# Rough steps of the second recurrence moved beside the second half of the shared experts

## What was changed

The 28 rough steps leave the leaky block and run in the items 35 to 62 of the second part, one step to an item, behind the item's first products. They use f16 inputs and a f16 copy of the input weights in place of the f32r ones, made beside the items, and add up in one PSUM bank (`acc`); the returned rows and all small products now share one bank in place of two. The leaky block starts with the 28 fine warm-up steps; its first input products are therefore fine ones. Its start values no longer need memsets of `h_hi`, `hd` and `ones16`, and the end of the second part no longer waits for its last store (the load of that chunk does).

```diff
@@ scan_layer
-        ones16 = sb("ones16", [2, CW], F16)
+        ones16 = sb("ones16", [2, CW], F16) if gate else ready["ones16"]
...
                 for i in range(CHUNKS // 2):
-                    c = (SKIP + 2 * i) % CHUNKS
+                    c = (SKIP - SKIP % 2 + 2 * i) % CHUNKS
                     if gate or c // 2 not in ready["loaded"]:
+                        if not gate:
+                            sp.wait_ge(*ready["stored"])
                         sp.dma_start(xs[:, c:c + 2], ...)
...
-                nc.gpsimd.memset(ones16[:], 2.0 ** 10).then_inc(zeroed, 1)
-                nc.gpsimd.memset(h_hi[:], 0.0).then_inc(zeroed, 1)
                 nc.gpsimd.memset(h_lo[:], 0.0).then_inc(zeroed, 1)
-                if leaky:
-                    nc.gpsimd.memset(hd[:], 0.0).then_inc(zeroed, 1)
...
@@ shared_part, end of the DMA queue's work
                 else:
-                    for b in range(2):
-                        sp.wait_ge(stored[b], 16 * (PART_GROUPS // 2))
                     sp.wait_ge(old_out, 16 * PART_GROUPS)
-                    sp.wait_ge(b_in, 48)
@@ shared_part, TensorE
                 def job(number, a, kind, j):
-                    out = px[number % 2]
-                    if number >= 2:
-                        pe.wait_ge(px_free[number % 2], number // 2)
+                    if number:
+                        pe.wait_ge(px_free, number)
...
+                def rough_step(s):
+                    if s == 0:
+                        pe.wait_ge(wr_hi_ready, 1)
+                        pe.wait_ge(b_in, 48)
+                        pe.wait_ge(hd_ready, 1)
+                    else:
+                        pe.wait_ge(hi_ready, s)
+                    pe.wait_ge(x16_ready, 2 * (s // 2) + 2)
+                    for m in range(KD):
+                        cols = slice(m * P, (m + 1) * P)
+                        for k in range(KD):
+                            nc.tensor.matmul(acc[:, m, :], scan["wx16"][:, k, cols], scan["x16"][s // 2 % 2][:, k, s % 2 * LANES:(s % 2 + 1) * LANES],
+                                             start=(m == 0 and k == 0), stop=False, skip_group_check=True)
+                    for m in range(KD):
+                        nc.tensor.matmul(acc[:, m, :], b2[:, m * P:(m + 1) * P], scan["ones16"][:, 0:LANES], start=False, stop=False, skip_group_check=True)
+                    for m in range(KD):
+                        for k in range(KD):
+                            mm = nc.tensor.matmul(acc[:, m, :], scan["wr_hi"][:, k, m * P:(m + 1) * P], scan["h_hi"][:, k, BATCH:], start=False,
+                                                  stop=(k == KD - 1), skip_group_check=True)
+                    mm.then_inc(pre_ready, 1)
...
                 for n in range(ITEMS):
                     first(n)
+                    if not first_part and 0 <= n - ROUGH_AT < ROUGH_STEPS:
+                        rough_step(n - ROUGH_AT)
@@ shared_part, ScalarE, behind the cast of the item
+                    if not first_part and 0 <= n - ROUGH_AT < ROUGH_STEPS:
+                        step = n - ROUGH_AT
+                        act.wait_ge(pre_ready, step + 1)
+                        nc.scalar.activation(scan["gt"], acc[:], ACT.Sigmoid, scale=keep["lk_inv"][:, 0:1]).then_inc(g_ready, 1)
+                        act.wait_ge(arg_ready, step + 1)
+                        nc.scalar.activation(scan["h_hi"][:, :, BATCH:], scan["gz"], ACT.Tanh).then_inc(hi_ready, 1)
@@ shared_part, VectorE, in an item
+                def rough_input(v, top):
+                    x16 = scan["x16"][v % 2]
+                    if top:
+                        dve.wait_ge(z_in[v % 2], 16 * (v // 2 + 1))
+                        nc.vector.tensor_scalar(x16, scan["z"][v % 2], scl[:, 0:1], TOP16, ALU.mult, ALU.min).then_inc(x16_ready, 1)
+                    else:
+                        dve.wait_ge(x16_ready, 2 * v + 1)
+                        nc.vector.tensor_scalar(x16, x16, -TOP16, None, ALU.max).then_inc(x16_ready, 1)
+                def rough_sum(s):
+                    z = scan["z"][s // 2 % 2][:, :, s % 2 * LANES:(s % 2 + 1) * LANES]
+                    dve.wait_ge(g_ready, s + 1)
+                    nc.vector.tensor_tensor(scan["gz"], scan["gt"], z, ALU.mult).then_inc(gz_ready, 1)
+                    dve.wait_ge(gz_ready, s + 1)
+                    dve.wait_ge(hd_ready, s + 1)
+                    nc.vector.tensor_tensor(scan["gz"], scan["gz"], scan["hd"][:, :, BATCH:], ALU.add).then_inc(arg_ready, 1)
+                def rough_left(s):
+                    dve.wait_ge(hi_ready, s + 1)
+                    nc.vector.tensor_tensor(scan["hd"][:, :, BATCH:], scan["h_hi"][:, :, BATCH:], decay[:].unsqueeze(2).broadcast_to([P, KD, LANES]),
+                                            ALU.mult).then_inc(hd_ready, 1)
...
@@ build
-        scan_layer(nc, "leaky", {}, x3, out, cond, ident, ones, 56, 28, True, 2, None, keep["scan"])
+        scan_layer(nc, "leaky", {}, x3, out, cond, ident, ones, 28, 0, True, 2, None, keep["scan"])
```

More of the change, by code:

```diff
@@ L49, in scan_layer @@
     SKIP = CHUNKS - WARM
-    assert WARM % 2 == 0 and WARM >= 4
+    assert WARM >= 4
     CHECK_LINKS = 4
@@ L490, in _ @@
                     nc.vector.tensor_copy(grow[:], pg[0][0:BATCH, :]).then_inc(row_out, 1)
[L491 to L496, removed]
+                dve.wait_ge(zeroed, 3 if gate else 1)
+                if gate:
+                    link(nc.vector.tensor_copy(h_hi[:, :, 0:BATCH], cond[:]))
+                else:
+                    dve.sem_inc(x_ready, KD)
+                nc.vector.tensor_tensor(h_lo[:, :, 0:BATCH], cond[:], h_hi[:, :, 0:BATCH], ALU.subtract).then_inc(h0_ready, 1)
                 if gate:
@@ L563, in warm_round @@
                 def warm_round():
-                    for k in range(KD):
-                        low(0, 0, SKIP, k)
                     if gate:
+                        for k in range(KD):
+                            low(0, 0, SKIP, k)
                         for i in range(1, 4):
@@ L660, in next_scan, with rough_state @@
     return {"xs": xs, "x_hi": x_hi, "x_lo": x_lo, "hist": hist, "xo": xo, "wr_hi": wr_hi, "wr_lo": wr_lo, "wx_hi": wx_hi, "wx_lo": wx_lo,
-            "b2": keep["b2"], "inv_scale": keep["lk_inv"], "decay": keep["decay"], "x_loaded": keep["lk_loaded"], "loaded": [g for g, _ in EARLY]}
+            "b2": keep["b2"], "inv_scale": keep["lk_inv"], "decay": keep["decay"], "x_loaded": keep["lk_loaded"], "loaded": [g for g, _ in EARLY],
+            "stored": (keep["stored"][(PART_GROUPS - 1 + 1) % 2], 16 * PART_GROUPS), **rough_state(keep["stage"])}
+def rough_state(stage):
+    f, g = stage[0][:], stage[1][:]
+    f16, g16 = f.bitcast(F16), g.bitcast(F16)
+    quad = lambda a: a.rearrange("p (k n) -> p k n", k=KD)
+    PAIR, STEP, STATE = KD * 2 * LANES, KD * LANES, KD * (LANES + BATCH)
+    return {"z": [quad(f[:, i * PAIR:(i + 1) * PAIR]) for i in range(2)],
+            "x16": [quad(f16[:, (4 + i) * PAIR:(5 + i) * PAIR]) for i in range(2)],
+            "hd": quad(f[:, 3 * PAIR:3 * PAIR + STATE]),
+            "wx16": quad(g16[:, 0:MATRIX]), "h_hi": quad(g16[:, MATRIX:MATRIX + STATE]),
+            "ones16": g16[0:2, MATRIX + STATE:MATRIX + STATE + CW],
+            "gt": quad(g[:, MATRIX - 2 * STEP:MATRIX - STEP]), "gz": quad(g[:, MATRIX - STEP:MATRIX])}
 def shared_part(nc, src, part, keep, x_in, x_out, dram):
@@ L692, in shared_part @@
         p2 = [psum(f"p2_{i}", [P, GW]) for i in range(KD)]
-        px = [psum(f"px{i}", [P, GW]) for i in range(4 - P1)]
+        px = psum("px", [P, GW])
         at = [EBASE]
@@ L753, in shared_part @@
             b_in, wr_hi_ready, wx_hi_ready, b_lo_ready, split_done = (sem(n) for n in ("b_in", "wr_hi_ready", "wx_hi_ready", "b_lo_ready", "split_done"))
+            acc = psum("acc", [P, KD, LANES])
+            z_in, rough_room, x16_ready = [sem("z_in0"), sem("z_in1")], sem("rough_room"), sem("x16_ready")
+            pre_ready, g_ready, gz_ready, arg_ready, hi_ready, hd_ready = (
+                sem(n) for n in ("pre_ready", "g_ready", "gz_ready", "arg_ready", "hi_ready", "hd_ready"))
         CHOSEN = 13
@@ L901, in _ @@
                             sp.dma_start(b2[1:2, :], b_lo[:]).then_inc(b_in, 16)
+                        v, second_step = divmod(n - (ROUGH_AT - 2), 2)
+                        if 0 <= v < ROUGH_STEPS // 2 and not second_step:
+                            load_pair(v)
                         for g, item in EARLY:
@@ L983, in spread_max @@
                     pe.wait_ge(chain, links)
-                    nc.tensor.matmul(px[0][0:w, 0:P], mxs[:, 0:w], ident[:], start=True, stop=True).then_inc(hop, 1)
+                    nc.tensor.matmul(px[0:w, 0:P], mxs[:, 0:w], ident[:], start=True, stop=True).then_inc(hop, 1)
                     pe.wait_ge(chain, links + 2)
-                    nc.tensor.matmul(px[0][:, P:P + w], full[0:w, :], diag[0:w, 0:w], start=True, stop=True).then_inc(hop, 1)
```

(60 more changed lines are left out.)

83 lines of the change are left out of this document (49 added, 34 removed).

## What the kernel has to compute

```python
# layer 2: two shared experts and 8 routed experts (top 2 of them for each token)
for e in range(N_SHARED):
    h = silu(x_flat @ s_w1[e].T) * (x_flat @ s_w3[e].T)
    shared_out = shared_out + h @ s_w2[e].T
...
x = x + (shared_out / N_SHARED + routed_out) / (N_SHARED + TOP_K)

# layer 3: a leaky recurrence over the 2048 time steps
def step(h, z_t):
    gate = sigmoid(h @ Wh.T + z_t @ Wz.T + b)
    h_new = tanh(h * (1 - alpha) + gate * z_t)
    return h_new, h_new
x = x + scan(step, cond, x)
```

## Baseline

| what | us |
|---|---|
| time, median of 3 (lowest to highest) | 2131.35 (2130.57 to 2132.01) |
| the profiled execution's own time | 2128.01 |
| its span in the trace | 2126.1 |
| TensorE (PE) busy, matmuls | 2037.1 |
| VectorE (DVE) busy | 1048.1 |
| ScalarE (ACT) busy | 769.9 |

### One profiled run, no edit

How to read it: one execution, slowest core, us unless ns; L and a number is a source line. 1 busy time by engine, 2 the same in 40 slices (tenths; PEclk the granted TensorE clock), 3 DMA queues, 4 the chain that set the end, 5 groups by cost and what they waited for, 6 DMA issues and landing times. The chain is left out here.

```text
span 2126.1 us, 45095 instructions
## 1 busy us (share of the span) xinstructions
PE 2037.1 (96%) x17984; PEld 1210.5 (57%) x17984; DVE 1048.1 (49%) x2208; ACT 769.9 (36%) x1668; POOL 197.9 (9%) x215
## 2 busy tenths in 40 slices
PE   7999979999999997999999999999999987999997
PEld 4999964444444443444444444444444445998886
DVE  5466646644764544111111175454524326777777
ACT  3333335422121333444344443122211126555554
POOL 0000000000073000111111120110201000000000
PEclk9999999999999998999999999999999989999999
DMA  7023337764252424999999764220302320001001
GB/s 279 2 100 122 123 110 188 220 189 139 100 198 68 153 98 144 223 206 204 202 199 207 170 198 166 78 90 12 133 15 90 109 80 1 3 3 41 39 39 42
DMA packets 242859, 254.29 MB, mean 120 GB/s; under 512 B 194088, under 2 KB 194222, under 8 KB 236048
## 3 DMA queue, kind: packets, MB, share of 16 engines
q1 hardware_dynamic: 229760, 216.60, 35.1%
q0 software_dynamic: 12944, 35.51, 6.3%
HBM read 150.00 MB, written 56.43 MB: 97 GB/s over the span
## 5 line engine op out<-in xcount | busy, mean ns | idle before, releaser
L936 PE MATMUL sh_p<-xh,arena 128*128 128x512 f16 x2048 | 613.5, 381 | 13.2 <-DVE xl L1158 7.3
L936 PE MATMUL sh_p<-xl,arena 128*128 128x512 f16 x1024 | 390.7, 382 | 0.0
L936 PEld LDWEIGHTS sh_p<-xh,arena 128*128 128x128 f16 x2048 | 200.7, 98 | 258.8 <-issue 16.0
L951 PE MATMUL sh_p<-sh_h_hi,arena 128*128 128x512 f16 x1024 | 306.6, 381 | 0.0
L1084 ACT ACTIVATE sh_sig<-sh_p,fac 128x512 f32<-128x512 f32 x128 | 87.9, 687 | 393.8 <-PE sh_p L936 390.0
L1518 PE MATMUL ro_pf<-arena,ro_xt 128*128 x852 | 197.6, 382 | 13.0 <-DMA ro_xt<-xh 11.2
L1574 DVE SCALAR_TENSOR_TENSOR ro_hs<-xres,fac,ro_hs 128x512 f16<-128x512 f32 x71 | 53.3, 751 | 309.3 <-ACT ro_hs L1561 309.3
L1364 DVE SCALAR_TENSOR_TENSOR sh_half_h<-sh_sig,sh_p 128x512 f32<-128x512 f32 x128 | 87.8, 686 | 236.1 <-ACT sh_sig L1084 236.1
L1090 ACT CAST sh_h_hi<-sh_full_h 128x512 f16<-128x512 f32 x128 | 79.0, 618 | 328.8 <-DVE sh_full_h L1367 328.8
L1518 PE MATMUL ro_py<-arena,ro_ht 128*128 x852 | 195.4, 379 | 0.7 <-DMA ro_ht<-ro_hs 0.7
L951 PE MATMUL sh_p<-sh_h_lo,arena 128*128 128x512 f16 x512 | 195.0, 381 | 0.0
(11 more groups left out here) (261 smaller groups left out, 3157.7 us busy)
## 6 DMA issues: line engine op xcount, KB each, us to landing
stage<-in_shared_w SPq DMA_DIRECT2D x29, 768.0 KB, 4.9
routed_rows<-xres SPq DMA_DIRECT2D x71, 256.0 KB, 2.6
stage<-in_norms_r SPq DMA_DIRECT2D x16, 1024.0 KB, 4.9
stage<-in_routed_w SPq DMA_DIRECT2D x16, 1024.0 KB, 4.8
stage<-in_norms SPq DMA_DIRECT2D x14, 1024.0 KB, 5.2
arena<-x SPq DMA_DIRECT2D x12, 1024.0 KB, 5.4
rnn_xs<-in_x SPq DMA_DIRECT2D x8, 1024.0 KB, 17.8
x<-xres SPq DMA_DIRECT2D x16, 512.0 KB, 2.7
```

The lines of the kernel that those rows point to most:

```text
L936: mm = nc.tensor.matmul(p1[u % P1][:], arena[:, w:w + P], x[slot(gl)][:, :, k, :], start=(j == 0), stop=(j == 3 * KD - 1))
L951: mm = nc.tensor.matmul(p2[m][:], arena[:, w:w + P], h[n % 2][:], start=(i == 0 and j == 0), stop=(i == HID - 1 and j == 2))
```

## A guess before measuring

The prediction took TensorE to set the pace in the shared experts' second part and the rough steps to be a chain. Its terms: 63 us go, 32 and 1 are added, so 30 us less, 2101 us, range 2093 to 2111.

## On the chip

The edit saved 1.5% of the run time.

| | before | changed |
|---|---|---|
| time, median (lowest to highest) | 2130.96 us of 4 runs (2128.48 to 2132.01) | 2097.76 us of 4 runs (2094.31 to 2101.77) |
| the profiled execution's own time, its span | 2128.01, 2126.1 | 2094.31, 2092.5 |

The changed kernel takes 0.9846 of the time (95% interval 0.9827 to 0.9866): 33.2 us less. Forecast were 30 us less and 2101 us.

The account below looks back on a forecast made before the run.

Parts of the forecast that it names:

- What bounds the second part of the shared experts: Shared experts, second part: TensorE sets the pace, busy all of 100 us, VectorE 43, ScalarE 16; no TensorE wait expected.
- What a rough step was: Leaky recurrence: rough steps form a chain, 2.30 us from start to start, of which 16 state matmuls need 0.49.
- What goes: From the shared experts' last matmul to the first fine step, 79.5 us lie between; 63 us of it go.
- What stays of it: Before the first fine step: TensorE's gap of 4 us and first input products of 12.5 stay, together 16.5 us.
- that of the first products: Start of the leaky block: 52 fine input matmuls take 12.5 us, between 15.3 on slow clock and 7.2 at full.
- What is added: In each of 28 items: 36 matmuls of 64 columns, with the switch about 1.15 us, 32 us in all.
- One bank for the returned rows: Shared experts' items: one bank is enough for the returned rows at one turn an item.
- The f16 weights on VectorE: Preparing the f16 weights on VectorE may cost 1 us once.
- The way to the other side: ScalarE and VectorE queues waiting on each other delay 28 items over 2.3 us each: 65 us more, 2135; slower: 0.04.

## Review

### Why the prediction was right, and which of its terms were off

The main cause of the 33 us is cover. The 28 rough steps of the leaky recurrence ran one after another, 66.0 us in all (1747.08 to 1813.12), and at full clock each took the 2.27 us of its chain of sigmoid, product, sum and tanh. Beside the items of the shared experts (64 pieces of work that keep TensorE busy, one step to each of 28 of them) the chain is hidden and a step costs only its matmuls, 1.28 to 1.31 us, 36.4 us in all. That is 29.6 of the 33.6 us between the two spans. The gap of TensorE in front of the leaky recurrence gives another 3.5 (7.55 to 4.04), the first input products take 2.9 back (5.90 to 8.76), and 2.5 and 0.8 us are small differences ahead of the moved steps and behind the first fine one.

The steps hardly got cheaper for TensorE. What a step of the kernel before asked of it can be estimated from the last ones at full clock: 16 state matmuls in 0.49 us, and 12 input products and a bias in 1.81, of which eight products fewer at 0.12 us each leave some 0.85; together about 1.35 us, against 1.28 now. With the same new steps run one after another behind the items the kernel took 2171.97 us (one run), 42 slower than before: without the cover nothing is gained. It also shows that such a step alone is worse than the old one (4.25 us at a granted clock of 0.50), so these 42 us, or the 74 to the changed kernel, are not what the cover is worth here.

How long TensorE stood idle for the chain in the kernel before (what waited, for what, us in total, times, longest):

```profile
PE leaky_acc L277 <- ACT leaky_h_hi L379: 11.7, 21, 0.6
```

This is not all of it. The 16 state matmuls, whose inputs come in two halves, were spread over 0.77 us where they need 0.49.

The chain of the kernel before, piece by piece from the last product to the next (chain of waits, start us, us, engine and line):

```profile
1759.80 0.30 DVE leaky_gz L521
1760.16 0.17 issue
1760.34 0.29 DVE leaky_gz L521
1760.65 0.30 DVE leaky_arg L524
1760.98 0.32 ACT leaky_h_hi L379
1761.34 0.30 PE leaky_acc L277 x4
1761.67 0.38 ACT leaky_gt L370
1762.07 0.30 DVE leaky_gz L521
```

2.27 us from product to product, and 0.30 of it TensorE.

Step by step:

- What bounds the second part of the shared experts. The forecast took TensorE for the engine that sets the pace, with half of VectorE and more of ScalarE free. It held: TensorE is busy 100 of 100 us after too, and with sigmoid, tanh and two VectorE products of every step done twice the items kept 9.05 and 9.52 us and the kernel took 2096.20. A step adds 0.9 us on ScalarE (1 forecast) and 1.7 on VectorE (2.5 forecast).
- What a rough step was. The forecast called it a chain of 2.30 us and read this from the last two steps. In these TensorE never waited: 0.49 us of state matmuls and 1.81 of fine input products fill the 2.30. The steps ahead of them, with 4 products in place of 12, were chains of 2.27 us with 0.57 idle wherever the clock was full. So the reading was right, and the row that it was taken from did not show it.
- What goes. Forecast 79.5 us between the shared experts' last matmul and the first fine step; the trace of the kernel before has 1733.63 to 1813.12, the same.
- What stays of it. Forecast 16.5 us, measured 12.8. The gap of TensorE came out at 4.04 (4 forecast); with the wait for the last stores put back it was 7.62, so dropping that wait is worth 3.6. The term that was mis-sized is that of the first products, now 52: 12.5 us forecast, 8.76 measured. They ran 0.6 us at full clock, 3.3 us at half (a granted clock of 0.50 from 1772.2 to 1775.5) and the rest at full. The forecast of 12.5 lies between all at half (15.3) and all at full (7.2), and amounts to about 10 us of half clock, which the kernel before had there (60 matmuls in 9.8 us at 0.50). Why the clock rose sooner stays open. The gap is not the reason: with the wait put back it was as long as before, and the half clock lasted 3.2 us.
- What is added. Forecast 1.15 us a step, 32 in all; measured 1.28 to 1.31, 36.4 in all. This is the other mis-sized term. I had taken the 30.6 ns of a run of 16 state matmuls for all 36; the 16 input matmuls took 35 ns each (1502.14 to 1502.70), the four of the bias 55 (1502.70 to 1502.92), and only the 16 of the state 31. Issuing the 36 matmuls twice added 1.27 us once more, so this number is work and not waiting.
- One bank for the returned rows. Forecast as free; alone in the kernel before it gave 1.0011 (0.9997 to 1.0025) and unchanged items. The Trainium skill's page "Perfetto Trace Analysis", section "Matmuls", advises that independent matmul groups rotate through different banks, so that the emptying of one overlaps the next. At one turn in 8 us this case's trace shows no cost without it: VectorE's addition ends at 1505.8 and the next turn comes at 1512.9.
- The f16 weights on VectorE. 1 us forecast; they are made at 1491.6 us, and the items 33 and 34 kept 8.21 us both, so nothing.
- The way to the other side, a delay of 2.3 us in each item by queues that wait for each other, did not come: even with four instructions of the step done twice a single item grew, by 0.45 us. Its time was also added up wrongly: 2.3 us in each of 28 items are some 65 us and would have given 2166, not 2135, which is reached at 1.2 us an item.

The two errors, 3.7 us too much left and 4.4 too little added, nearly cancel, as does the 1 us that was not spent; the 3 us by which the forecast of 2101 misses the median are in the main the 2.5 and 0.8 us that it had no term for. That it lies so near is partly luck.

What stays open: 2.5 us of the 33.6 between the two traces lie in the first three items of the second part, where the clock rose at different times. I take them for chance, since these items differ by 1.1 us from trace to trace in kernels that are alike there. But the kernel before has the slowest of all seven traces (25.9 us; the others 22.6 to 23.8) and is the only one of them with two banks for the returned rows. One bank alone in the kernel before had 23.2 us there, and yet no shorter time over 10 runs (1.0011), so the bank is hardly the reason; one trace of each kernel can't settle it.

### What to carry to other kernels

A serial recurrence whose step is short on TensorE and long in hand-overs should run beside work that saturates TensorE, one step to an item, behind the item's first products: what is paid is the step's matmuls, and what is won is the time by which its chain is longer (here about 1 us of 2.27 in each step). Before building it, take the item's length, subtract the chain, and look whether the busiest other engine still fits; here 6 us of slack in 9 made even 1.8 us more of instructions in each step free. What the moved steps had been covering themselves is bared where they leave; count it (here the first fine input products, 8.8 us where the rough ones had taken 5.9).

### What was not expected of the hardware

- A chain alone went with half clock. With the rough steps uncovered TensorE waited 1.93 us in each step of 4.25 and the granted clock was 0.50 for all of 111 us; its 36 matmuls took 2.3 us in place of 1.28. The Trainium skill's page "TensorE: Matmul & The Clock Gate", section "HAM oscillation — how this bites in real kernels", tells of a kernel whose bursts of about 2 us are parted by DMA waits of 3 to 5 us, and each burst starts at the half rate. In this run the waits are for ScalarE and only 1.93 us long, and the clock did not leave the half rate at all.
- TensorE can be busy all the time at half clock. In the kernel before with one bank for the returned rows, it was busy for 25.0 of 25.0 us of rough steps at a granted clock of 0.50; in the kernel before itself steps of the same work had 0.99 (1755 to 1800 us). No run shows what made the difference.
- Half clock cost little where the chain was nearly the limit: at 0.50 the steps of the kernel before took 2.38 us with TensorE always busy, at 0.99 they took 2.27 with 0.57 idle.
- A gap of 7.6 us or of 4.0 us in front of the same 52 products left their length alone (8.72 and 8.76 us).
- Matmuls of 64 columns with a weight load each follow one another at 31 ns. The Trainium skill's page "TensorE: Matmul & The Clock Gate", section "Back-to-back issue gap", gives columns / 2.4 + 2.5 ns for a matmul by itself at full clock, from which I estimate 29 for 64 columns, and says that this counts too little for small ones with a weight load. The trace agrees: it is 2 ns above, for the input matmuls 6.
